# Writing out the FFN loops and pairing the 64-row half block of an adaLN block kernel

## The chip, the cores and the metric

The kernel runs on one core of a Trainium2 chip. The metric is the device time of one execution in microseconds (us). The engines of the core work side by side and wait for each other through semaphores: PE multiplies matrices (its weight loads are listed as PEld), DVE and POOL do elementwise arithmetic, ACT does activations and casts, SP issues DMA transfers.

## What is computed

The input x has 8 batches of 512 tokens with 1024 features. A block of two halves is computed: a masked "attention" product with GELU, and a low-rank FFN, each behind a layer norm that is scaled, shifted and gated by values made from a conditioning vector. The FFN half is where the change lies:

```python
h = layernorm(x) * (1 + cb) + sb
P = h @ U1                                    # 1024 -> 256
H = P @ V1 + b1                               # 256 -> 2 * 2752
act = silu(H[..., :2752]) * H[..., 2752:]
Z = act @ U2                                  # 2752 -> 256
x = x + gb * (Z @ V2 + b2)                    # 256 -> 1024
```

## The kernel before

All products are made in float32r with operands split into a high part and the rest (`_hi`, `_lo`), so that one product is three matmuls: hi by hi, hi by lo, lo by hi (`three`, L490). A matmul has 128 rows of weights, 128 columns of them, and 512 tokens.

The kernel has two stages. The attention stage runs over the batches, with a hardware loop over batches 2 to 6. The FFN stage begins at about 438 us and runs over the 8 batches. Its inner dimension 2752 is cut into 22 blocks (`IB`) of 128 rows, of which the last, block 21, has 64: 21 * 128 + 64 = 2752. It is called the half block here.

Each engine has its own list of instructions, written by hand as a function `batch(b, q, last)`, and the semaphores alone tie the lists together. On each of SP, PE, ACT and DVE batch 0 is written straight, a hardware loop of three turns (`Fori(1, NB // 2)`) holds two batches (1 and 2, 3 and 4, 5 and 6), and batch 7 is written straight again. POOL has a loop of 8 turns (L1396).

Per block i the engines do this. PE makes the gate and the up product (`h_product`, six matmuls each, from `pt` and `v1`; the half block has both in one product of six). ACT makes `act` from the gate by SiLU (L982). DVE multiplies it by up (L1269). ACT casts the product to `act_hi` (L991), and DVE subtracts that to get `act_lo` (`act_lo_part`, L1276). PE then adds block i to z, two halves of 128 columns (r = 0, 1), in PSUM banks 4 and 5 (`z_product`, L778): six matmuls, for r = 0 three and for r = 1 three. For the half block they use 64 rows: 

```python
last = three(bank[:, 4 + r, :], u2_hi[0:w, i, cols], u2_lo[0:w, i, cols],
             act_hi[0:w, slot, :], act_lo[0:w, slot, :], i == 0, i == IB - 1)
```

PE's z product runs two blocks behind its h product. At the end of a batch (L809) PE does: h product 21, z product 19, the gate product of block 0 of the next batch, z products 20 and 21, then 18 matmuls of the next batch's blocks 0 and 1, then the output product with `v2`. Behind z product 21 ACT makes `z_hi` (L1015) and DVE `z_lo` (L1286), for which the output product waits.

Beside that POOL works for the output: it multiplies `v2` by the gate (`gate_v2`, L1379), subtracts `v2_hi`, which ACT casts at blocks 16 to 19 (L998, L1383), and then adds the gated bias to the residual in eight pieces (`bias_x2`, L1393). DVE adds the output product to these (L1295).

The weights of the FFN are brought in as 18 pieces in a ring of three raw buffers; SP loads a piece (`raw_load`), ACT casts it (`weight_hi`, L960), POOL subtracts (`weight_lo`, L1346). The last piece of U2 has a part of 128x256 and the half block's part of 64x256. This is done by 493 us, within batch 0.

Of the kernel before, what the change touches and what calls it, by code (L numbers as in the profile page):

```python
# [34 lines left out]
P = 128  # L35
# [4 lines left out]
def adaln_block(nc, x, w1, w2t, b2, mask, u1, v1, u2, v2, b1_main, b1_tail, b2f, ct, wmod, out):  # L40
# [37 lines left out]
    with ExitStack() as ctx:  # L78
# [163 lines left out]
        w_hi_ready = sem("w_hi_ready")  # L242
        w_ready = sem("w_ready")
        pt_in = [sem("pt_in0"), sem("pt_in1")]
        gate_done = sem("gate_done")
# [64 lines left out]
        for q, (a, e) in enumerate(GROUPS):  # L310
# [12 lines left out]
            if rest:  # L323
                parts.append((u2[a + full * P:e, :].rearrange("(i p) r -> p i r", i=1), rest, 1, R, full * R,
                              u2_hi[0:rest, i0 + full:i0 + full + 1, :],
                              u2_lo[0:rest, i0 + full:i0 + full + 1, :]))
            pieces.append(parts)
            piece_of["u2", q] = len(pieces)
        PIECES = len(pieces)

        def raw_part(slot, part):
            _, rows, blocks, n, off, _, _ = part
            return raw[0:rows, slot, off:off + blocks * n].rearrange("p (k n) -> p k n", k=blocks)

# [14 lines left out]
        def _(sp):  # L349
# [130 lines left out]
            batch(0, 0, False)  # L480
            with sp.Fori(1, NB // 2) as i:
                batch(i * 2 - 1, 1, False)
                batch(i * 2, 0, False)
# [5 lines left out]
        def _(pe):  # L489
# [288 lines left out]
            def z_product(b, q, i):  # L778
                pe.wait_ge(act_lo_ready, b * IB + i + 1)
                if i % 4 == 0:  # L780
                    pe.wait_ge(w_ready, piece_of["u2", i // 4])
                if at_start(b, i == 0):
                    pe.wait_ge(gb_ready, 1)
                elif i == 0:
                    pe.wait_ge(z_lo_ready, b * 2)
                w = width[i]
                slot = (q * IB + i) % 4
                for r in range(RB):
                    cols = slice(r * P, (r + 1) * P)
                    last = three(bank[:, 4 + r, :], u2_hi[0:w, i, cols], u2_lo[0:w, i, cols],  # L790
                                 act_hi[0:w, slot, :], act_lo[0:w, slot, :], i == 0, i == IB - 1)
                last.then_inc(z_step, 1)
# [49 lines left out]
            batch(0, 0, False)  # L842
            with pe.Fori(1, NB // 2) as i:
                batch(i * 2 - 1, 1, False)
# [5 lines left out]
        def _(ae):  # L850
# [134 lines left out]
            def act_hi_part(b, q, i):  # L985
# [3 lines left out]
                if not at_start(b, i < 4):  # L989
                    ae.wait_ge(z_step, b * IB + max(i - 3, 0))  # L990
                nc.scalar.activation(act_hi[0:w, slot, :], act[0:w, i % 2, :], ACT.Copy).then_inc(act_hi_ready, 1)  # L991

# [25 lines left out]
            batch(0, 0, False)  # L1018
            with ae.Fori(1, NB // 2) as i:
                batch(i * 2 - 1, 1, False)  # L1020
# [5 lines left out]
        def _(dve):  # L1026
# [245 lines left out]
            def act_lo_part(b, q, i):  # L1272
                w = width[i]
                slot = (q * IB + i) % 4
                dve.wait_ge(act_hi_ready, b * IB + i + 1)
                nc.vector.tensor_tensor(act_lo[0:w, slot, :], act[0:w, i % 2, :], act_hi[0:w, slot, :],  # L1276
                                        ALU.subtract).then_inc(act_lo_ready, 1)
# [26 lines left out]
            batch(0, 0, False)  # L1304
            with dve.Fori(1, NB // 2) as i:
                batch(i * 2 - 1, 1, False)
# [5 lines left out]
        def _(pool):  # L1312
# [33 lines left out]
            def weight_lo(m):  # L1346
                for n, part in enumerate(pieces[m]):

                    pool.wait_ge(w_hi_ready, sum(len(p) for p in pieces[:m]) + n + 1)
                    last = nc.gpsimd.tensor_tensor(part[6], raw_part(m % 3, part), part[5], ALU.subtract)  # L1350
                last.then_inc(w_ready, 1)


# [41 lines left out]

            with pool.Fori(0, NB) as b:  # L1396
                gate_v2(b)
# [46 lines left out]
```

## Time and profile before

| What | Value |
|---|---|
| Time, median of 3 runs | 1254.88 us (1254.66 to 1256.98) |
| The profiled execution's own time | 1254.12 us |
| Its span, first to last instruction | 1252.3 us |
| PE busy | 1193.5 us, 95% |
| DVE busy | 672.5 us, 54% |
| ACT busy | 402.4 us, 32% |
| POOL busy | 320.1 us, 26% |
| Mean granted TensorE clock | 0.989 |

A matmul's listed duration (0.39 us) is longer than the distance to the next (0.23 us), because matmuls are pipelined; the distance between starts is what counts. In the rows below, a bracket behind an instruction is the time that its engine sat idle before it, and what ended that wait; "issue" is idle time in which the profile shows nothing that was waited for. Instructions of one line that follow each other without a gap are merged into one row with a count (x2). The granted clock is given as a share: 1.00 is 2.4 GHz, 0.50 is 1.2 GHz.

### The profile page before, as it was taken

The numbers are of one execution on the slowest core, as the hardware profiler recorded it, in microseconds if no ns is written. First come the engines' busy times: TensorE is split into PE (matmuls) and PEld (weight loads), VectorE is DVE, ScalarE is ACT, GpSimd is POOL, SyncE is SP. The second block draws the span as 40 slices with busy tenths as digits, with TensorE's granted clock in tenths as the row PEclk, the third lists the DMA queues.
The fourth block names the chain that finished last, engine by engine and source line by source line (L and its number), as shares of the span: only waits on it lengthen the run. The fifth ranks groups of instructions, "written<-read, shape, count | busy, mean of one in ns | idle before, by whom it ended". The sixth has DMA issues, their size and how long they took to land.

```text
span 1252.3 us, 15955 instructions
## 1 busy us (share of the span) xinstructions
PE 1193.5 (95%) x5617; PEld 952.4 (76%) x5617; DVE 672.5 (54%) x1041; ACT 402.4 (32%) x675; POOL 320.1 (26%) x256
## 2 busy tenths in 40 slices
PE   7877999999999899999999999999999999999997
PEld 4445678877786678788888878878877888887885
DVE  0838699999996544543543443353353354345344
ACT  0122334344343364413322313322331332232331
POOL 0023221332323175600420240060060042024014
PEclk9999899999999899999999999999999999999999
DMA  9796635535448464250141042024015013104101
GB/s 344 289 379 243 260 142 195 231 140 223 168 176 301 155 187 170 68 168 1 51 137 49 17 140 80 1 91 144 1 68 169 1 51 135 51 16 140 47 1 68
DMA packets 54064, 165.79 MB, mean 132 GB/s; under 512 B 4976, under 2 KB 9456, under 8 KB 51952
## 3 DMA queue, kind: packets, MB, share of 16 engines
q1 hardware_dynamic: 54000, 164.86, 36.3%
q8 instruction: 49, 0.80, 0.3%
q14 instruction: 15, 0.12, 0.0%
HBM read 122.84 MB, written 42.01 MB: 132 GB/s over the span
## 4 chain that ended last, share of the span: by engine, by line
PE 84%; DVE 8%; DMA 3%; issue 2%; ACT 1%; SPq 1%; POOL 1%; DVEq 0%; ACTq 0%
PE bank L492 26%; PE bank L494 25%; PE bank L493 25%; PE bank L562 4%; DVE nrm L1054 2%; PE bank L658 2%; DMA x<-in_x 2%; PE bank L527 1%; DVE bn L1212 1%; DMA wm_sb<-in_wmod 1%; DVE h_lo L1155 1%; DVE bn L1044 1%; POOL g L1330 1%; DVE xr L1207 1%; ACT h_hi L875 0%
## 5 line engine op out<-in xcount | busy, mean ns | idle before, releaser
L1269 DVE SCALAR_TENSOR_TENSOR act<-bank,b_sb,act 128x512 f32<-128x512 f32 (+1 forms) x176 | 132.0, 750 | 393.3 <-PE bank L494 378.0
L982 ACT ACTIVATE act<-bank,b_sb 128x512 f32<-128x512 f32 (+1 forms) x176 | 121.2, 689 | 516.8 <-PE bank L494 511.8
L492 PE MATMUL bank<-pt,v_hi 128*128 128x512 f32 x688 | 269.4, 392 | 5.9 <-issue 4.4
L493 PE MATMUL bank<-pt,v_hi 128*128 128x512 f32 x688 | 268.4, 390 | 0.0
L494 PE MATMUL bank<-pt,v_lo 128*128 128x512 f32 x688 | 268.4, 390 | 0.0
L1383 POOL TENSOR_TENSOR v_lo<-v2g,v_hi 128x512 fp32r<-128x512 f32 x32 | 41.4, 1294 | 567.8 <-ACT v_hi L998 567.8
L1276 DVE TENSOR_TENSOR act_lo<-act,act_hi 128x512 fp32r<-128x512 f32 (+1 forms) x176 | 172.7, 985 | 0.0
L492 PEld LDWEIGHTS bank<-pt,v_hi 128*128 128x128 f32 x688 | 129.4, 188 | 36.4 <-issue 7.7
L494 PEld LDWEIGHTS bank<-pt,v_lo 128*128 128x128 f32 x688 | 129.5, 188 | 26.9
L493 PEld LDWEIGHTS bank<-pt,v_hi 128*128 128x128 f32 x688 | 129.4, 188 | 26.8
L492 PE MATMUL bank<-act_hi,u_hi 128*128 128x512 f32 (+1 forms) x352 | 139.3, 396 | 1.5 <-DVE act_lo L1276 1.3
L494 PE MATMUL bank<-act_hi,u_lo 128*128 128x512 f32 (+1 forms) x352 | 137.1, 389 | 0.0
L493 PE MATMUL bank<-act_lo,u_hi 128*128 128x512 f32 (+1 forms) x352 | 137.1, 389 | 0.0
L875 ACT ACTIVATE h_hi<-bank,now 128x512 fp32r<-128x512 f32 x128 | 84.6, 686 | 112.8 <-PE bank L562 112.7
L991 ACT ACTIVATE act_hi<-act 128x512 fp32r<-128x512 f32 (+1 forms) x176 | 109.7, 623 | 3.3 <-DVE act L1269 3.3
L1155 DVE SCALAR_TENSOR_TENSOR h_lo<-bank,now,h_hi 128x512 fp32r<-128x512 f32 x128 | 92.8, 746 | 32.7 <-ACT h_hi L875 32.3
L1393 POOL TENSOR_TENSOR x2t<-gbb_bc,x2t 128x512 f32<-128x512 f32 x64 | 94.6, 1511 | 0.0
L1330 POOL TENSOR_TENSOR g<-g,now_ga 128x512 f32<-128x512 f32 x64 | 74.7, 1176 | 71.2 <-ACT g L880 62.0
L492 PEld LDWEIGHTS bank<-act_hi,u_hi 128*128 128x128 f32 (+1 forms) x352 | 66.1, 188 | 22.5 <-DVE act_lo L1276 9.5
L562 PE MATMUL bank<-ident,nrm 128*128 128x128 f32 x480 | 70.7, 280 | 12.9 <-DVE nrm L1054 9.1
L494 PEld LDWEIGHTS bank<-act_hi,u_lo 128*128 128x128 f32 (+1 forms) x352 | 66.0, 188 | 13.9
L493 PEld LDWEIGHTS bank<-act_lo,u_hi 128*128 128x128 f32 (+1 forms) x352 | 66.1, 188 | 13.1
(114 smaller groups left out, 1571.6 us busy)
## 6 DMA issues: line engine op xcount, KB each, us to landing
wm_sb<-in_wmod SPq DMA_DIRECT2D x10, 2048.0 KB, 12.3
xr<-in_x SPq DMA_DIRECT2D x16, 1024.0 KB, 6.8
x_dram<-xr SPq DMA_DIRECT2D x16, 1024.0 KB, 4.3
x2t<-x_dram SPq DMA_DIRECT2D x32, 512.0 KB, 4.0
out<-x2t SPq DMA_DIRECT2D x32, 512.0 KB, 4.7
xs<-in_x SPq DMA_DIRECT2D x7, 2048.0 KB, 8.0
pt_dram<-pt_st SPq DMA_DIRECT2D x8, 1024.0 KB, 3.9
pt<-pt_dram SPq DMA_DIRECT2D x8, 1024.0 KB, 6.8
```

What stands on the lines that cost most here:

```text
L492: nc.tensor.matmul(acc, s_hi, m_hi, start=start, stop=False)
L493: nc.tensor.matmul(acc, s_hi, m_lo, start=False, stop=False)
L494: return nc.tensor.matmul(acc, s_lo, m_hi, start=False, stop=stop)
L562: last = nc.tensor.transpose(bank[:, 2 + k % 2, n * P:(n + 1) * P], src[:, n, k * P:(k + 1) * P], ident[:])
L875: nc.scalar.activation(h_hi[:, k, :], bank[:, 2 + k % 2, :], ACT.Copy, scale=scale[:, k:k + 1]).then_inc(hi_ready, 1)
L982: nc.scalar.activation(act[0:w, i % 2, :], bank[0:w, i % 2, :], ACT.Silu, bias=b1_sb[0:w, i, 0:1]).then_inc(silu_done, 1)
L991: nc.scalar.activation(act_hi[0:w, slot, :], act[0:w, i % 2, :], ACT.Copy).then_inc(act_hi_ready, 1)
L1155: nc.vector.scalar_tensor_tensor(h_lo[:, k, :], bank[:, 2 + k % 2, :], scale[:, k:k + 1], h_hi[:, k, :], ALU.mult, ALU.subtract).then_inc( ...
L1269: nc.vector.scalar_tensor_tensor(act[0:w, i % 2, :], up, b1_sb[0:w, i, 1:2], act[0:w, i % 2, :], ALU.add, ALU.mult).then_inc(act_done, 1)
L1276: nc.vector.tensor_tensor(act_lo[0:w, slot, :], act[0:w, i % 2, :], act_hi[0:w, slot, :], ALU.subtract).then_inc(act_lo_ready, 1)
L1330: nc.gpsimd.tensor_tensor(g[:, t, :], g[:, t, :], now_ga[:, t:t + 1].to_broadcast([P, TOK]), ALU.mult).then_inc(g_ready, 1)
L1393: nc.gpsimd.tensor_tensor(half, gbb2_bc[:, h * HALF:(h + 1) * HALF], half, ALU.add).then_inc(x2_biased, 1)
```

## The change

Two things change, both in the FFN stage.

The loops over the FFN batches of SP, PE, ACT, DVE and POOL are written out: a Python loop in place of `Fori`. The loops of the attention stage stay.

The half block's z product is issued as three pairs. For r = 0 it uses rows 0 to 63 of the array as before, for r = 1 rows 64 to 127, and the two stand next to each other for each of the three terms. For this U2's half block for r = 1 is loaded to rows 64 to 127 (two pieces of 64x128 in place of one of 64x256), and `act_hi` and `act_lo` of the half block are written twice, to rows 64 to 127 first and then to rows 0 to 63; the signal comes from the second. POOL subtracts the weights of rows 64 to 127 behind waits of its own (`half_lo_ready`).

```diff
             if rest:
-                parts.append((u2[a + full * P:e, :].rearrange("(i p) r -> p i r", i=1), rest, 1, R, full * R,
-                              u2_hi[0:rest, i0 + full:i0 + full + 1, :],
-                              u2_lo[0:rest, i0 + full:i0 + full + 1, :]))
+                for r in range(RB):
+                    cols, rows = slice(r * P, (r + 1) * P), slice(r * rest, (r + 1) * rest)
+                    parts.append((u2[a + full * P:e, cols].rearrange("(i p) r -> p i r", i=1), rows, 1, P, full * R,
+                                  u2_hi[rows, i0 + full:i0 + full + 1, cols],
+                                  u2_lo[rows, i0 + full:i0 + full + 1, cols]))
...
-            with sp.Fori(1, NB // 2) as i:
+            for i in range(1, NB // 2):
                 batch(i * 2 - 1, 1, False)
                 batch(i * 2, 0, False)
...
                 w = width[i]
                 slot = (q * IB + i) % 4
-                for r in range(RB):
-                    cols = slice(r * P, (r + 1) * P)
-                    last = three(bank[:, 4 + r, :], u2_hi[0:w, i, cols], u2_lo[0:w, i, cols],
-                                 act_hi[0:w, slot, :], act_lo[0:w, slot, :], i == 0, i == IB - 1)
+                if w == P:
+                    for r in range(RB):
+                        cols = slice(r * P, (r + 1) * P)
+                        last = three(bank[:, 4 + r, :], u2_hi[:, i, cols], u2_lo[:, i, cols],
+                                     act_hi[:, slot, :], act_lo[:, slot, :], i == 0, False)
+                else:
+                    terms = ((u2_hi, act_hi), (u2_hi, act_lo), (u2_lo, act_hi))
+                    for t, (weight, moving) in enumerate(terms):
+                        for r in range(RB):
+                            rows = slice(r * w, (r + 1) * w)
+                            last = nc.tensor.matmul(bank[:, 4 + r, :], weight[rows, i, r * P:(r + 1) * P],
+                                                    moving[rows, slot, :], start=False, stop=t == len(terms) - 1)
                 last.then_inc(z_step, 1)
...
-            with pe.Fori(1, NB // 2) as i:
+            for i in range(1, NB // 2):
...
+                if w < P:
+                    nc.scalar.activation(act_hi[w:P, slot, :], act[0:w, i % 2, :], ACT.Copy)
                 nc.scalar.activation(act_hi[0:w, slot, :], act[0:w, i % 2, :], ACT.Copy).then_inc(act_hi_ready, 1)
...
-            with ae.Fori(1, NB // 2) as i:
+            for i in range(1, NB // 2):
...
                 dve.wait_ge(act_hi_ready, b * IB + i + 1)
+                if w < P:
+                    nc.vector.tensor_tensor(act_lo[w:P, slot, :], act[0:w, i % 2, :], act_hi[0:w, slot, :],
+                                            ALU.subtract)
                 nc.vector.tensor_tensor(act_lo[0:w, slot, :], act[0:w, i % 2, :], act_hi[0:w, slot, :],
                                         ALU.subtract).then_inc(act_lo_ready, 1)
...
-            with dve.Fori(1, NB // 2) as i:
+            for i in range(1, NB // 2):
...
                     pool.wait_ge(w_hi_ready, sum(len(p) for p in pieces[:m]) + n + 1)
+                    if not isinstance(part[1], int) and part[1].start:
+                        pool.wait_ge(w_ready, m)
+                        pool.wait_ge(half_lo_ready, n)
                     last = nc.gpsimd.tensor_tensor(part[6], raw_part(m % 3, part), part[5], ALU.subtract)
+                    if m == HALF_PIECE and n < len(pieces[m]) - 1:
+                        last.then_inc(half_lo_ready, 1)
                 last.then_inc(w_ready, 1)
+                if m == HALF_PIECE:
+                    pool.wait_ge(w_ready, m + 1)
...
-            with pool.Fori(0, NB) as b:
+            for b in range(NB):
                 gate_v2(b)
                 bias_x2(b)
```

What this does to the order of instructions is seen at three places. The first is PE's list at the half block, between z product 20 and the first product of the next batch. Names read output<-moving,weights; `u_hi` and `u_lo` are U2's parts. Before (batch 0):

```order
L492 MATMUL bank<-act_hi,u_hi 128x512
L493 MATMUL bank<-act_lo,u_hi 128x512
L494 MATMUL bank<-act_hi,u_lo 128x512
L492 MATMUL bank<-act_hi,u_hi 128x512
L493 MATMUL bank<-act_lo,u_hi 128x512
L494 MATMUL bank<-act_hi,u_lo 128x512
L492 MATMUL bank<-pt,v_hi 128x512
```

These are the six matmuls of the half block (two per column half and term) and the first of the next product. Now, from the last of z product 20 on:

```order
L500 MATMUL bank<-act_hi,u_lo 128x512
L804 MATMUL bank<-act_hi,u_hi 128x512 x2
L804 MATMUL bank<-act_lo,u_hi 128x512 x2
L804 MATMUL bank<-act_hi,u_lo 128x512 x2
L498 MATMUL bank<-pt,v_hi 128x512
```

The six stand term by term now, the two column halves of a term next to each other. The second place is DVE's list, from the multiplication of the half block to z_lo. Before:

```order
L1269 SCALAR_TENSOR_TENSOR act<-bank,b_sb,act 64x512
L1276 TENSOR_TENSOR act_lo<-act,act_hi 128x512
L1276 TENSOR_TENSOR act_lo<-act,act_hi 64x512
L1286 TENSOR_TENSOR z_lo<-bank,z_hi 128x512 x2
L1269 SCALAR_TENSOR_TENSOR act<-bank,b_sb,act 128x512
```

Now:

```order
L1285 SCALAR_TENSOR_TENSOR act<-bank,b_sb,act 64x512
L1295 TENSOR_TENSOR act_lo<-act,act_hi 128x512
L1293 TENSOR_TENSOR act_lo<-act,act_hi 64x512
L1295 TENSOR_TENSOR act_lo<-act,act_hi 64x512
L1305 TENSOR_TENSOR z_lo<-bank,z_hi 128x512 x2
L1285 SCALAR_TENSOR_TENSOR act<-bank,b_sb,act 128x512
```

One subtraction of 64 rows stands ahead of the one that PE waits for. The third place is PE's list at the end of the loop's second batch (2, 4 or 6). Before:

```order
L492 MATMUL bank<-v_hi,z_hi 128x512
L493 MATMUL bank<-v_lo,z_hi 128x512
L494 MATMUL bank<-v_hi,z_lo 128x512
L843 REGISTER_ALU
L843 COMPARE_AND_BRANCH
L492 MATMUL bank<-pt,v_hi 128x512
```

The branch goes back to the loop's first product, or on to batch 7. Now, at the end of batch 2:

```order
L498 MATMUL bank<-v_hi,z_hi 128x512
L499 MATMUL bank<-v_lo,z_hi 128x512
L500 MATMUL bank<-v_hi,z_lo 128x512
L498 MATMUL bank<-pt,v_hi 128x512
L499 MATMUL bank<-pt,v_hi 128x512
```

The branch is gone, and the next batch's product follows the output product.

## Rows read from the trace of the kernel before

**Rows 1.** Page, part 1: busy us (share of the span) xinstructions.

```profile
PE 1193.5 (95%) x5617; PEld 952.4 (76%) x5617; DVE 672.5 (54%) x1041; ACT 402.4 (32%) x675; POOL 320.1 (26%) x256
```

**Rows 2.** Timeline of PE, batch 0: start us, us, engine, what [idle <-releaser].

```profile
525.69 0.40 PE L494 MATMUL bank<-act_hi,u_lo 128*128 128x512 f32 x1
526.12 0.49 PE L492 MATMUL bank<-act_hi,u_hi 64*128 64x512 f32 x1
526.45 0.39 PE L493 MATMUL bank<-act_lo,u_hi 64*128 64x512 f32 x1
526.46 0.18 PEld L494 LDWEIGHTS bank<-act_hi,u_lo 64*128 64x128 f32 x1
...
527.70 0.50 PE L492 MATMUL bank<-pt,v_hi 128*128 128x512 f32 x1
```

**Rows 3.** Timeline of PEld: first weight load of four half blocks.

```profile
726.40 0.18 PEld L492 LDWEIGHTS bank<-act_hi,u_hi 64*128 64x128 f32 x1 [0.47 <-DVE act_lo L1276]
...
829.14 0.18 PEld L492 LDWEIGHTS bank<-act_hi,u_hi 64*128 64x128 f32 x1 [0.47 <-DVE act_lo L1276]
...
929.29 0.18 PEld L492 LDWEIGHTS bank<-act_hi,u_hi 64*128 64x128 f32 x1 [0.47 <-DVE act_lo L1276]
...
1033.44 0.18 PEld L492 LDWEIGHTS bank<-act_hi,u_hi 64*128 64x128 f32 x1 [0.47 <-DVE act_lo L1276]
```

**Rows 4.** Timelines of ACT, DVE and POOL, each alone, batch 0.

```profile
523.30 0.63 ACT L991 ACTIVATE act_hi<-act 64x512 fp32r<-64x512 f32 x1 [0.37 <-DVE act L1269]
...
523.18 1.19 DVE L1276 TENSOR_TENSOR act_lo<-act,act_hi 128x512 fp32r<-128x512 f32 x1
524.29 1.77 DVE L1276 TENSOR_TENSOR act_lo<-act,act_hi 64x512 fp32r<-64x512 f32 x1
...
523.79 1.73 POOL L1393 TENSOR_TENSOR x2t<-gbb_bc,x2t 128x512 f32<-128x512 f32 x1
525.48 1.73 POOL L1393 TENSOR_TENSOR x2t<-gbb_bc,x2t 128x512 f32<-128x512 f32 x1
```

**Rows 5.** Timeline of PE at three joints: loop entry, two back edges.

```profile
542.79 0.39 PE L492 MATMUL bank<-pt,v_hi 128*128 128x512 f32 x1
...
745.52 0.49 PE L492 MATMUL bank<-pt,v_hi 128*128 128x512 f32 x1 [2.27 <-issue]
...
948.22 0.49 PE L492 MATMUL bank<-pt,v_hi 128*128 128x512 f32 x1 [2.10 <-issue]
```

**Rows 6.** Busy time by stretch: from:to, length, busy us (count) by engine, PEclk, DMA.

```profile
741.00:748.00 7.00, 4.73 (x21) 3.56 (x21) 2.25 (x4) 0.79 (x2) 0.00 (x0) 1.00 0.69 221
...
949.30:952.70 3.40, 3.40 (x10) 2.63 (x9) 0.00 (x0) 1.21 (x2) 0.00 (x0) 0.50 0.63 241
...
1150.00:1252.00 102.00, 95.25 (x416) 77.38 (x415) 41.46 (x52) 27.95 (x47) 16.91 (x12) 1.00 0.14 48
```

**Rows 7.** Timelines of POOL and ACT; POOL by line (busy, mean ns).

```profile
490.68 1.87 POOL L1350 TENSOR_TENSOR u_lo<-raw,u_hi 128x256 fp32r<-128x256 f32 x2 [2.48 <-ACT u_hi L960]
...
502.43 0.62 ACT L998 ACTIVATE v_hi<-v2g 128x512 fp32r<-128x512 f32 x1
...
L1379 POOL TENSOR_TENSOR v2g<-v2g,gb_bc 128x512 f32<-128x512 f32 x32 | 40.3, 1286 | 0.0
```

**Rows 8.** DVE by line and form (busy, mean ns); a row of its timeline.

```profile
L1276 DVE TENSOR_TENSOR act_lo<-act,act_hi 128x512 fp32r<-128x512 f32 x168 | 159.1, 947 | 0.0
...
L1276 DVE TENSOR_TENSOR act_lo<-act,act_hi 64x512 fp32r<-64x512 f32 x8 | 14.1, 1768 | 0.0
...
495.19 2.89 DVE L1276 TENSOR_TENSOR act_lo<-act,act_hi 128x512 fp32r<-128x512 f32 x1
```

**Rows 9.** PE by line and form: busy us, mean ns of one.

```profile
L527 PE MATMUL bank<-wm_sb,c_pad 128*32 128x512 f32 x160 | 20.4, 639 | 6.9 <-issue 5.7 <-DMA wm_sb<-in_wmod 1.2
```

**Rows 10.** Timeline of PE, last batch: its two longer gaps.

```profile
1232.02 0.50 PE L492 MATMUL bank<-act_hi,u_hi 128*128 128x512 f32 x1 [1.29 <-DVE act_lo L1276]
...
1237.38 0.50 PE L492 MATMUL bank<-v_hi,z_hi 128*128 128x512 f32 x1 [2.01 <-DVE z_lo L1286]
```

More of the change, by code:

```diff
@@ L243, in adaln_block @@
         w_ready = sem("w_ready")
+        half_lo_ready = sem("half_lo_ready")
         pt_in = [sem("pt_in0"), sem("pt_in1")]
@@ L329, in adaln_block @@
         PIECES = len(pieces)
+        HALF_PIECE = piece_of["u2", len(GROUPS) - 1] - 1
         def raw_part(slot, part):
             _, rows, blocks, n, off, _, _ = part
-            return raw[0:rows, slot, off:off + blocks * n].rearrange("p (k n) -> p k n", k=blocks)
+            if isinstance(rows, int):
+                rows = slice(0, rows)
+            return raw[rows, slot, off:off + blocks * n].rearrange("p (k n) -> p k n", k=blocks)
         raw_count = []
```

## The prediction

> **What bounds the kernel now.** I read the page first. PE is busy for 95% of the span [rows 1], so a gain or a loss counts only if it changes when PE issues matmuls. The change touches the FFN stage alone (438 to 1252 us), so I read PE's timeline there next. Its matmuls of 512 columns follow each other every 0.23 us, and in each of the eight batches that beat breaks at the same place, the half block (block 21, 64 rows): between the last matmul of block 20 and the first of block 21 lie 0.43 us in place of 0.23 [rows 2]. All eight batches name DVE's act_lo as what ended that wait (four of the eight are shown) [rows 3]. Third, I read the timelines of DVE, POOL and ACT just ahead of it. The act_lo of the half block ends at 524.29 + 1.77 = 526.06, and PE's first matmul stands 0.06 us behind that [rows 2, 4]. So the half block is the one place of a batch where PE has no slack: whatever comes before that act_lo's end is paid by PE in full, eight times. Fourth, the batch pitch: from half block to half block it is 100.15 us, but 102.74 from 726.40 to 829.14 and 104.15 from 929.29 to 1033.44 [rows 3]. These are the two back edges of the loop.
>
> **The loops.** At both back edges PE sits idle and the trace shows nothing that it waits for: 2.27 and 2.10 us, called issue [rows 5]. Where straight code enters the loop (542.79) there is no gap, and batch 0, written straight, keeps the beat, so code without a jump costs PE nothing here [rows 5]. Behind the second gap the granted clock is 0.50 for 3.4 us, half of 2.4 GHz, in which matmuls take twice their time: 3.4 / 2 = 1.7 us by the clock, 1.6 by the pitches (104.15 - 102.74 = 1.4, plus 0.2 by which the first gap was longer) [rows 3, 6]. Written out, both jumps are gone: (102.74 - 100.15) + (104.15 - 100.15) = **6.6 us gained** against this execution, of which 5.0 are stall and 1.6 the clock. The loops of the other four engines cost nothing to remove: their work at the joints runs beside PE's.
>
> **Weights of the half block.** They now come in two pieces of 64x128 instead of one of 64x256: a DMA, a cast and a subtraction more, and POOL's new waits, all in batch 0. POOL's subtractions for this group end at 490.68 + 1.87 = 492.55, its gating of v2 stands right behind them, four operations of 1.29, to about 497.7, and ACT casts the first result at 502.43 [rows 7]. The additions are at most as much as both pieces of before took on POOL together, 1.87, so nearly 5 us of slack cover them: I cost them at nothing. Without that cover it would be up to 1.9 us, once.
>
> **The copies for the second row half.** Both act_hi and act_lo of the half block must now also stand in rows 64 to 127: one more ACT cast and one more DVE subtraction, the new one first. ACT: 523.30 + 0.63 = 523.93 moves to about 524.5, another cast later. DVE is busy with act_lo of block 20 until 523.18 + 1.19 = 524.37, and what it then waits for is not ACT but POOL [rows 4]. The rows show it: POOL's addition of 523.79 ends at 525.52, and the DVE instruction issued at 524.29 ends 0.54 us after that; POOL's next, issued at 525.48, ends at 527.21, 1.15 us after the DVE one [rows 4]. One of the two stands still while the other runs, and they take turns. The eight half-block act_lo have a mean of 1768 ns against 947 for all others [rows 8], so this is so in every batch. Of all act_lo that met POOL, 62 waited for one operation of it and one for two (495.19, 2.89 us) [rows 8].
> Now the sum for one batch. The first copy (rows 64 to 127) is issued at about 524.6, still inside POOL's turn, and ends at 526.06, where today the only one ends. Then POOL, waiting since 525.48, has its turn until 527.21. The second copy ends 0.54 later, at 527.75, and PE starts at 527.80 in place of 526.12: **1.69 us lost**. Bounds: 0.54 if DVE goes twice in a row, and 1.69 + 1.15 + 0.54 if it lost a turn as at 495.19. I take the turn, since eight pairs of consecutive act_lo (blocks 20 and 21) had a POOL operation between them and none had not.
> On this one point the Trainium skill, "VectorE: DVE Perf Modes", section "Two Vector instructions with no wait between them", has a rule: a Vector instruction whose output starts in another quadrant of partitions than that of the one before is held until that one has finished. By it the second copy (output at partition 0, behind one at 64) would be issued only at 526.06, not 0.08 us ahead as the row of 524.29 is, and the turn would go to POOL the more surely. No row of this trace has such a pair; the sum stays as it is.
>
> **The row pairs.** Today block 21 takes PE from 526.12 to the next 128-row matmul at 527.70, 1.58 us: a first step of 0.33, four of 0.23, and what is left, 0.32 [rows 2]. If the two matmuls of a pair, in different rows of the array and different banks, run at the same time, three steps are left: 0.33 + 0.23 + 0.32 = 0.88, **0.70 us gained**. That PE does overlap matmuls on different parts of its array is seen in the modulation products: 160 of them, each on one of four column groups of 32, have a mean of 639 ns and yet fill 20.4 us together, where one after the other they would need 102 [rows 9]. Bounds: 0 (no overlap for row groups) and 0.70; I take 0.70, as the nearest row shows full overlap. The extra steps at both ends of the block (0.33, 0.32) are paid today already.
>
> **Sum of the half block.** 1.69 - 0.70 = 0.99 us lost per batch, times 8 = **7.9 us**. Behind it z_hi, z_lo and the output product move with PE; in the first seven batches 18 matmuls (4.1 us) cover the z chain, and in the last the chain moves by the same 0.99.
>
> **The clock.** PE now idles some 1.9 us ahead of each half block. From the first half block on, the trace has four gaps of over a microsecond: 2.27, 2.10, 1.29 and 2.01 us; one of them, the 2.10, was followed by half clock, while the stretches with the others show 1.00 [rows 5, 6, 10]. The seven new gaps that stand alone are shorter than three of these, and I count none of them. In the last batch the new gap of 1.9 and the old one of 2.0 stand only 0.9 us apart, and no row of this stage shows two so close; I count one stretch of half clock there, 1.6 us. Bounds: none, and eight.
>
> **Sum.** The profiled execution took 1254.12 us (span 1252.3 and 1.8 around it). 1254.12 - 6.6 + 7.9 + 1.6 = 1257.0. The median of the runs, 1254.88, lies 0.76 above the profiled execution; the same change on it gives **1257.8 us**, 0.23% above. A measurement of this kernel tells about 0.2% (2.5 us) from no change.
>
> **Rivals.**
> 1. Faster: the second copy follows the first without POOL between. Then PE loses 0.54 and gains 0.70, and the half block is worth 8 x 0.16 = 1.3 us: 1254.88 - 6.6 - 1.3 = 1247.0. It decides below a delay of 0.70 + 6.6 / 8 = 1.5 us per batch. For it: the second copy waits for no semaphore. Against it: the eight pairs and 62 of 63. Chance 0.10.
> 2. The pairs do not overlap: 8 x 0.70 = 5.6 more, 1263.4. Against it: the column groups. For it: no row has row groups. Chance 0.10.
> 3. Weight loads hold the pairs up: each load would wait for the matmul in its own rows to end, twice 0.18 per block, 8 x 0.36 = 2.9 more, 1260.7. The rows speak against it: the load of 526.46 runs beside the matmul of 526.45 in the same 64 rows [rows 2]. It is a rule of the Trainium skill, "TensorE: Matmul & The Clock Gate", section "Part 3: Packing small matmuls — row/col tiling", which says that weight loads overlap with running matmuls only where the row group differs; by that rule it would be 1260.7, and the trace disagrees for a single row group. Chance 0.05.
> 4. The lone gaps drop the clock as well: from three stretches on, 1261 to 1269. Chance 0.08.
> 5. The loops' stall stays, because straight code is fetched no faster: 5.0 us more, 1262.8. Against it: 542.79. Chance 0.02.
>
> **How the numbers follow.** The forecast has 0.65: with no stretch of half clock 1256.2, with one 1257.8, with two 1259.4, each give or take 1 us, because the before execution's own clock differs from run to run. About 0.31 of the 0.65 lies within 0.2% of 1254.88 (up to 1257.4), 0.32 above, 0.02 below. With the rivals: faster 0.12, same 0.31, slower 0.57. The range of 8 in 10 leaves out rival 1 and the upper part of rival 4: 1254 to 1263.6. The forecast's own range is 1255 to 1260.5.
>
> **What will show it.** Right: no issue gap on PE at the joints of batches 2 and 4; two 64x512 act_lo per batch, one POOL addition between them; PE idle 1.9 us ahead of the pairs, named by act_lo; pairs whose matmuls start almost together, 0.9 us from the first to the next 128-row matmul; batch pitch 101.1. Wrong: pairs 0.23 apart (rival 2), a DVE pair without POOL between (rival 1), a clock of 0.5 behind most half blocks (rival 4).

## The result, and the profile after

The changed kernel takes 1260.72 us (median of 8 runs, 1258.51 to 1262.87), the kernel before 1254.8 in the runs beside it: a ratio of 1.0044, 95% interval 1.0031 to 1.0057. It is slower by 0.44%, as forecast in sign, and 2.9 us above the 1257.8 that was predicted: within the range of 8 in 10 (1254 to 1263.6), and 0.2 us above the upper end of the forecast's own range (1255 to 1260.5).

The profiled execution took 1262.61 us (span 1260.8, mean granted clock 0.982, against 1254.12, 1252.3 and 0.989 before). It lies in the upper part of the runs. They fall into two groups: 1258.5 to 1259.5 at a mean clock of 0.985 to 0.986, and 1261.9 to 1262.9 at 0.982.

Part 1 of the page of the changed kernel answers to [rows 1] (busy us, share of the span, number of instructions).

```profile
PE 1194.1 (95%) x5617; PEld 953.3 (76%) x5617; DVE 683.7 (54%) x1049; ACT 407.3 (32%) x684; POOL 324.8 (26%) x257
```

PE does the same 5617 matmuls. DVE has 8 instructions more and ACT 9. About half of DVE's 11.2 us more is the copies' own work, by the 0.69 us that one takes with POOL held back (shown below), and about half is time in which they stand still. This page doesn't tell why the kernel got slower; the half block does. The timeline of PE in batch 0 answers to [rows 2] (start, us, engine, what, and in brackets the idle time ahead of it with what ended it):

```profile
525.33 0.39 PE L500 MATMUL bank<-act_hi,u_lo 128*128 128x512 f32 x1
...
527.43 0.50 PE L804 MATMUL bank<-act_hi,u_hi 64*128 64x512 f32 x2 [1.71 <-DVE act_lo L1295]
527.77 0.40 PE L804 MATMUL bank<-act_lo,u_hi 64*128 64x512 f32 x2
528.01 0.39 PE L804 MATMUL bank<-act_hi,u_lo 64*128 64x512 f32 x2
528.33 0.50 PE L498 MATMUL bank<-pt,v_hi 128*128 128x512 f32 x1
```

Between the start of block 20's last matmul and that of the first pair lie 2.10 us, where 0.43 were before. Gaps of PE are given from start to start here, if nothing else is said; the idle time in the bracket, 1.71 us, is shorter by the listed duration of a matmul. Each x2 row is one pair, both matmuls in one row of 0.39 to 0.50 us; from the first pair to the next 128-row matmul are 0.89 us, where 1.58 were. The timelines of ACT, DVE and POOL at the same place, each alone, answer to [rows 4]:

```profile
523.59 0.63 ACT L1007 ACTIVATE act_hi<-act 64x512 fp32r<-64x512 f32 x1
...
522.84 1.17 DVE L1295 TENSOR_TENSOR act_lo<-act,act_hi 128x512 fp32r<-128x512 f32 x1
524.26 1.46 DVE L1293 TENSOR_TENSOR act_lo<-act,act_hi 64x512 fp32r<-64x512 f32 x1 [0.24 <-ACT act_hi L1007]
525.73 1.65 DVE L1295 TENSOR_TENSOR act_lo<-act,act_hi 64x512 fp32r<-64x512 f32 x1
...
523.43 1.74 POOL L1419 TENSOR_TENSOR x2t<-gbb_bc,x2t 128x512 f32<-128x512 f32 x1
525.13 1.70 POOL L1419 TENSOR_TENSOR x2t<-gbb_bc,x2t 128x512 f32<-128x512 f32 x1
```

The three ends to read are 525.17, 526.83 and 527.38. The first copy (L1293) is issued at 524.26, in POOL's turn; POOL's addition ends at 525.17, and the copy 0.55 later, at 525.72. POOL's next addition, issued at 525.13, then has its turn until 526.83, and the second copy, issued at 525.73, ends 0.55 after that, at 527.38. PE starts 0.05 later. DVE's groups by line and form show that all eight batches have both long subtractions (busy us, mean ns):

```profile
L1295 DVE TENSOR_TENSOR act_lo<-act,act_hi 64x512 fp32r<-64x512 f32 x8 | 13.2, 1652 | 0.1
L1293 DVE TENSOR_TENSOR act_lo<-act,act_hi 64x512 fp32r<-64x512 f32 x8 | 11.7, 1458 | 1.9 <-ACT act_hi L1007 1.9
```

The waits of PE (us in total, times, longest) now begin with that wait, while the "issue" wait of L492 with its two gaps [rows 5] is gone:

```profile
PE bank L804 <- DVE act_lo L1295: 13.7, 8, 1.7
...
PE bank L498 <- DVE z_lo L1305: 2.0, 1, 2.0
```

The joint after batch 2, where 2.27 us of issue stood, is the last matmul of the output product followed 0.23 us later by the next batch's first:

```profile
748.63 0.39 PE L500 MATMUL bank<-v_hi,z_lo 128*128 128x512 f32 x1
748.86 0.39 PE L498 MATMUL bank<-pt,v_hi 128*128 128x512 f32 x1
```

Last, the clock. The timeline of PEld gives the starts of the half blocks, as [rows 3] did; three of them:

```profile
630.17 0.19 PEld L804 LDWEIGHTS bank<-act_hi,u_hi 64*128 64x128 f32 x2 [2.14 <-DVE act_lo L1295]
...
1036.25 0.19 PEld L804 LDWEIGHTS bank<-act_hi,u_hi 64*128 64x128 f32 x2 [2.14 <-DVE act_lo L1295]
...
1139.02 0.19 PEld L804 LDWEIGHTS bank<-act_hi,u_hi 64*128 64x128 f32 x2 [2.14 <-DVE act_lo L1295]
```

With the others (732.87, 834.00, 935.14, 1240.13), the pitch is 101.12 us where the clock stays up, which is the 100.15 of before and 0.97. It is 102.7 behind 527.43, 630.17 and 1036.25. The busy times by stretch say why, as in [rows 6] (from:to, length, busy us (count) of PE, PEld, DVE, ACT and POOL, PEclk, DMA):

```profile
528.80:532.20 3.40, 3.40 (x10) 2.65 (x9) 2.04 (x3) 0.72 (x2) 3.40 (x4) 0.50 0.40 154
631.20:634.60 3.40, 3.40 (x9) 2.62 (x10) 1.97 (x3) 1.06 (x2) 3.40 (x4) 0.50 0.49 154
735.00:738.40 3.40, 3.40 (x16) 2.82 (x15) 1.45 (x3) 1.21 (x2) 3.40 (x4) 1.00 0.44 147
...
1037.40:1040.80 3.40, 3.40 (x9) 2.62 (x9) 2.04 (x3) 0.95 (x2) 3.40 (x3) 0.50 0.44 154
...
1242.20:1249.00 6.80, 5.89 (x14) 4.65 (x15) 1.91 (x4) 0.02 (x1) 0.00 (x0) 0.50 0.00 0
```

Behind three of the seven gaps that stand alone, 3.4 us ran at half clock (9 or 10 matmuls in place of 16); behind the other four, that of 732.87 (the row from 735.00) among them, the clock stayed at 1.00. In the last batch 6.8 us ran at half.

So the 8.49 us between the two profiled executions are, by the starts of the half blocks: 0.36 less in what lies before the first half block, its new gap left out; 8 x 0.97 = 7.8 more at the half blocks; 6.6 less at the joints; 3 x 1.6 = 4.8 more for three stretches at half clock; and 2.75 more for the last batch's stretch (from the last half block to the end 20.69 us, before 18.63; without the 0.69 that the pairs gain there it would be 2.75 longer). Together these are 8.4.

### The profile page after: what moved, and what is told of

It is laid out like the page before. It is cut to its first block, busy times and chain, and to the rows that moved or that the text cites. A ratio compares the mean times of both kernels' runs of the same rounds, so it can differ in the third digit from the quotient of the medians.

```text
span 1260.8 us, 15161 instructions
## 1 busy us (share of the span) xinstructions
PE 1194.1 (95%) x5617; PEld 953.3 (76%) x5617; DVE 683.7 (54%) x1049; ACT 407.3 (32%) x684; POOL 324.8 (26%) x257
## 4 chain that ended last, share of the span: by engine, by line
PE 81%; DVE 10%; ACT 2%; issue 2%; DMA 2%; SPq 1%; POOL 1%; DVEq 0%; ACTq 0%
PE bank L498 24%; PE bank L500 24%; PE bank L499 24%; PE bank L568 4%; DVE nrm L1070 2%; PE bank L664 2%; DMA x<-in_x 2%; PE bank L533 2%; DVE bn L1228 1%; DVE act_lo L1295 1%; DVE h_lo L1171 1%; DVE act_lo L1293 1%; DVE bn L1060 1%; DMA wm_sb<-in_wmod 1%; POOL g L1349 1%
## 5 line engine op out<-in xcount | busy, mean ns | idle before, releaser
L498 PE MATMUL bank<-act_hi,u_hi 128*128 128x512 f32 x336 | 132.1, 393 | 1.3 <-DVE act_lo L1295 1.3
L500 PE MATMUL bank<-act_hi,u_lo 128*128 128x512 f32 x336 | 130.8, 389 | 0.0
L499 PE MATMUL bank<-act_lo,u_hi 128*128 128x512 f32 x336 | 130.8, 389 | 0.0
L1419 POOL TENSOR_TENSOR x2t<-gbb_bc,x2t 128x512 f32<-128x512 f32 x64 | 98.0, 1567 | 0.0
L498 PEld LDWEIGHTS bank<-act_hi,u_hi 128*128 128x128 f32 x336 | 63.0, 188 | 18.4 <-DVE act_lo L1295 5.9
L568 PEld LDWEIGHTS bank<-ident,nrm 128*128 128x128 f32 x480 | 57.3, 145 | 24.7 <-DVE h_lo L1171 8.7
L498 PE MATMUL bank<-h_hi,attn_hi 128*128 128x512 f32 x176 | 73.2, 416 | 2.5 <-DVE mod_sum L1133 2.2
```

The lines of the kernel that those rows point to most:

```text
L498: nc.tensor.matmul(acc, s_hi, m_hi, start=start, stop=False)
L499: nc.tensor.matmul(acc, s_hi, m_lo, start=False, stop=False)
L500: return nc.tensor.matmul(acc, s_lo, m_hi, start=False, stop=stop)
L568: last = nc.tensor.transpose(bank[:, 2 + k % 2, n * P:(n + 1) * P], src[:, n, k * P:(k + 1) * P], ident[:])
L1419: nc.gpsimd.tensor_tensor(half, gbb2_bc[:, h * HALF:(h + 1) * HALF], half, ALU.add).then_inc(x2_biased, 1)
```

## The experiments

The theory: the loops are worth what their back edges cost; the pairs overlap; the second copy of act_lo costs 1.67 us because POOL takes a turn between the two copies; and PE's gap of 2.1 us lets the clock drop. The rivals: the parts are not worth that by themselves; the gap comes from something else that the pairs need (their row switch, their loads); the length of the gap sets how often the clock drops.

**The two parts alone.** The loops written out in the kernel before, nothing else:

```diff
-            with pe.Fori(1, NB // 2) as i:
+            for i in range(1, NB // 2):
```

(and so on SP, ACT, DVE and POOL).

> The loops of the FFN stage alone are written out on all five engines; the half block stays as before. Theory (loops are worth the 5.0 us of stall at two back edges, and the stretch of half clock behind one of them): 1248.2 to 1249.8 us against 1254.8, no issue gap on PE at the joints, batch pitch 100.15 throughout. Rival (the stall moves to the fetch of straight code): about 1254.8.

Measured: 1246.9 us (1246.45 to 1247.52), a ratio of 0.9933 (0.9919 to 0.9946), 1.3 us below the expected range. The pitch of the half blocks is 100.13 to 100.16 at all seven joints, the gap ahead of them 0.43 at most, and no stretch at half clock is left among the batches. The profiled execution (1246.90) is 7.2 us below that of before: 6.6 from the back edges and 0.65 in front of the first half block, whose place differs from trace to trace. The medians are 8.4 us apart, since only one of the nine runs of before beside this one was faster than its profiled execution. The whole gain is there, and writing out the loops has no price.

Only PE's loop written out, the other four kept:

> Of the kernel before, PE's FFN loop alone is written out; SP, ACT, DVE and POOL keep theirs. Theory (only PE's own back edge stood on the path): the time of all loops written out, 1246.9, within 1 us. Rival (the other engines' back edges stand right behind and take PE's place): between 1248 and 1255.3 us.

Measured: 1247.55 us, 0.9939 (0.9924 to 0.9954), pitch 100.15. PE's timeline at the joint after batch 2:

```profile
741.63 0.39 PE L494 MATMUL bank<-v_hi,z_lo 128*128 128x512 f32 x1
741.86 0.39 PE L492 MATMUL bank<-pt,v_hi 128*128 128x512 f32 x1
```

The beat of 0.23 us goes on. The gain is that of PE's branch, within the runs' spread. The Trainium skill, "Runtime: NRT & Kernel Launch", section "Instruction fetch mechanics", has the rule for it: a taken branch to code that isn't among the instructions at hand has to fetch that code before the engine goes on. The traces agree: 2.27 and 2.10 us of idle PE with the branch; none without. The pages also count the instruction blocks that were fetched. Writing out PE's loop, and nothing else, took five off queue q8 (its line in part 3 of the page, number and MB, before and then with PE's loop written out), while the other instruction queue, q14, stayed at 15:

```profile
q8 instruction: 49, 0.80, 0.3%
...
q8 instruction: 44, 0.72, 0.2%
```

The pairs alone, with all loops kept:

```diff
-            for i in range(1, NB // 2):
+            with pe.Fori(1, NB // 2) as i:
```

(and so on the other engines of the changed kernel).

> The row pairs and their copies alone; all FFN loops stay as before. Theory (each batch loses 1.67 us to the second subtraction, which waits for a turn of POOL, and gains 0.69 by the pairs; the longer gap drops the clock in some batches at 1.6 us each): 1254.8 + 7.8 + three to five stretches = 1267 to 1271 us, pitch 101.1 in the batches without a back edge or a clock stretch. Rival (clock stretches have nothing to do with the gap): 1262.6.

Measured: 1265.15 us, 1.0078 (1.0063 to 1.0093), some 2 us below the expected range. The waits of PE hold both costs, and the stretch behind the first back edge runs at half clock:

```profile
PE bank L804 <- DVE act_lo L1295: 13.6, 8, 1.7
...
PE bank L498 <- issue: 4.6, 2, 2.3
```

```profile
750.40:753.80 3.40, 3.40 (x9) 2.62 (x9) 0.00 (x0) 1.20 (x2) 0.00 (x0) 0.50 0.69 249
```

Of the lone gaps at the half blocks one of seven (that of 527.40) is followed by half clock here, where the changed kernel has three of seven with the same gap of 2.1 us. So the parts are not quite additive: 8.4 us gained by the loops and 9.9 lost by the pairs would leave 1.5 us, and the two together lose 5.5 to 5.9. The 4 us between are the size of two or three stretches; in the two profiled executions the changed kernel has two lone stretches more.

**What the gap comes from.** The changed kernel without the two copies (its second column half is then made from what these rows held before):

```diff
-                if w < P:
-                    nc.vector.tensor_tensor(act_lo[w:P, slot, :], act[0:w, i % 2, :], act_hi[0:w, slot, :],
-                                            ALU.subtract)
```

(and ACT's in the same way).

> The changed kernel without the two copies to rows 64 to 127 (act_hi by ACT, act_lo by DVE); the second column half of the half block is then computed from what these rows held before. Theory (the copies alone make the loss): the gap ahead of the pairs is 0.43 us between matmul starts as before the change, pairs gain 0.69 in each batch, loops 5.0 and up to 1.6: 1254.8 - 5.0 - 5.5 = 1244.3, down to 1242.7 us, and no half clock in the batches but the last. Rival (the pairs' row mode itself makes PE wait): a gap of 2 us stays and the time stays near 1260.

Measured: 1242.73 us, 0.9893 (0.9878 to 0.9911). The gap is 0.43 again and the pitch 99.47, which is the 100.15 of the loops alone less 0.68. The pairs by themselves gain what they should; the copies take it away.

The changed kernel with POOL held back: it makes the fifth of its eight additions only when the half block's act_lo is done.

```diff
+                    if m == 4:
+                        pool.wait_ge(act_lo_ready, b * IB + IB)
                     nc.gpsimd.tensor_tensor(half, gbb2_bc[:, h * HALF:(h + 1) * HALF], half,
```

> The changed kernel with one wait more: POOL begins the fifth of its eight bias additions only when the half block's act_lo is done, so that DVE's three last subtractions of a batch run without POOL. Theory (the loss is POOL's turn between the two copies): both copies take 0.55 to 0.7 us each, the gap ahead of the pairs shrinks from 2.1 us between matmul starts to 0.4 or less, and the time is 1254.8 - 5.0 - 5.5 - up to 1.6 for the small waits that go as well, and up to 1.6 of clock: 1241 to 1244.5 us. Rival (a second subtraction and cast cost that much by themselves): near 1260.

Measured: 1242.36 us, 0.9896 (0.9881 to 0.9911), in the expected range. The timelines of DVE and POOL in batch 0:

```profile
523.54 0.69 DVE L1293 TENSOR_TENSOR act_lo<-act,act_hi 64x512 fp32r<-64x512 f32 x1 [0.74 <-ACT act_hi L1007]
524.24 0.68 DVE L1295 TENSOR_TENSOR act_lo<-act,act_hi 64x512 fp32r<-64x512 f32 x1
...
525.07 3.79 POOL L1421 TENSOR_TENSOR x2t<-gbb_bc,x2t 128x512 f32<-128x512 f32 x3 [3.58 <-DVE act_lo L1295]
```

The same two copies, with POOL silent, take 0.69 and 0.68 us instead of 1.46 and 1.65. The gap falls from 2.10 to 0.60 (0.4 or less was expected; PE still waits for the second copy), the pitch from 101.12 to 99.38, and behind the seven lone half blocks no stretch at half clock is left. The 18.4 us gained on the changed kernel are 8 x 1.74 = 13.9 and some 4.5 that fit the clock. Of the 1.74, 1.50 lie in the gap; the rest is mostly a small wait of PE for block 20's act_lo, two steps of 0.32 and 0.34 in place of 0.23, which the hold takes away as well. The copies' price was POOL's turn, not the copies; and the pairs by themselves don't make the clock fall at the lone half blocks, since without the long gap it stays up there.

The hold without the pairs, to see what the pairs are worth when POOL is out of the way (the kernel before, its loops written out, and the same wait):

```diff
-            with pool.Fori(0, NB) as b:
+            for b in range(NB):
...
+                    if m == 4:
+                        pool.wait_ge(act_lo_ready, b * IB + IB)
```

> The loops written out and POOL's wait of the run before (fifth bias addition only behind the half block's act_lo), but the half block as six matmuls in 64 rows, without pairs and copies. Theory (POOL's turn also delays the one act_lo of the kernel before, but PE sees only 0.1 to 0.3 us of it per batch, so the pairs are worth 0.69 less the 0.2 that their copies still cost): 1246.9 less 8 x 0.1 to 0.3 = 1244.5 to 1246 us, 2 to 4 us above the pairs with the wait. Rival (the wait does the work and the pairs nothing): 1242.4, the same as with the pairs.

Measured: 1245.7 us, 0.9927 (0.9914 to 0.9941), pitch 99.80, gap 0.32. Against it the pairs with the hold gain 0.42 per batch, 3.3 us in all. They gain 0.69 and give 0.28 back, because PE waits 0.60 rather than 0.32 for the second copy.

**The order of the pairs.** With the hold, the pair that needs act_lo last (the second and the third pair change places), and PE's wait for act_lo in front of that pair alone:

```diff
-                pe.wait_ge(act_lo_ready, b * IB + i + 1)
+                pe.wait_ge(act_lo_ready if width[i] == P else act_hi_ready, b * IB + i + 1)
...
-                    terms = ((u2_hi, act_hi), (u2_hi, act_lo), (u2_lo, act_hi))
+                    terms = ((u2_hi, act_hi), (u2_lo, act_hi), (u2_hi, act_lo))
                     for t, (weight, moving) in enumerate(terms):
+                        if moving is act_lo:
+                            pe.wait_ge(act_lo_ready, b * IB + i + 1)
```

> The changed kernel with POOL's wait and with the act_lo pair as the last of the three: PE starts the half block when act_hi is there, and waits for act_lo only ahead of the third pair. Theory (what is left of the gap, 0.6 us between starts, is the wait for the second act_lo copy, and two pairs cover it): 0.43 or less between starts, pitch 99.0 to 99.2, 1242.4 less 1.5 to 3 = 1239.4 to 1241 us. Rival (the gap is the change to 64-row mode and stays): 1242.4.

Measured: 1240.06 us (1238.03 to 1241.58), 0.9881 (0.9865 to 0.9897), gap 0.32, pitch 99.10: the 0.28 are back. It is 1.2% faster than the kernel before and 1.6% faster than the changed one, the best of all that ran.

The same order without the hold, in the changed kernel (it is the second and the third pair that change places, where the expectation says the first and the third):

```diff
-                    terms = ((u2_hi, act_hi), (u2_hi, act_lo), (u2_lo, act_hi))
+                    terms = ((u2_hi, act_hi), (u2_lo, act_hi), (u2_hi, act_lo))
                     for t, (weight, moving) in enumerate(terms):
+                        if moving is act_lo:
+                            pe.wait_ge(act_lo_ready, b * IB + i + 1)
```

> The changed kernel with the first and the third row pair changed places: the pair that reads act_lo and its copy comes last of the three (its stop follows), the pair that needs the output row act_hi comes first, and nothing is done about POOL's turn between the two copies, which still takes 1.67 us. Theory (the gap is POOL's turn, and 64-row pairs that need no late copy can run beside it): the two pairs that don't need the second copy, 0.56 us by the starts of the changed kernel's pairs (528.327 less 527.772), run before the gap, which falls from 2.10 to about 1.5 us and no longer lies in front of the whole half block; 8 x 0.56 = 4.5 us less than the changed kernel's 1260.7: 1256.2, and up to 1250 where the half-clock stretches behind the gap go too, since none stood behind a gap of 0.6 us. Rival (the pairs' order doesn't matter, since the first of them waits for act_hi, which lands as late): 1260 and a gap of 2.1 us.

Measured: 1252.01 us (1250.61 to 1253.86), 0.9975 (0.9964 to 0.9987). PE's timeline in batch 0:

```profile
524.59 0.50 PE L806 MATMUL bank<-act_hi,u_hi 64*128 64x512 f32 x2
524.93 0.40 PE L806 MATMUL bank<-act_hi,u_lo 64*128 64x512 f32 x2
526.38 0.50 PE L806 MATMUL bank<-act_lo,u_hi 64*128 64x512 f32 x2 [1.05 <-DVE act_lo L1297]
526.80 0.50 PE L498 MATMUL bank<-pt,v_hi 128*128 128x512 f32 x1
```

Two pairs run ahead of the gap, which is 1.45 us from start to start. The pitch is 100.70, 0.42 less than in the changed kernel rather than the expected 0.56: the pair behind the gap is followed by a step of 0.42 (526.38 to 526.80), where the third of three pairs has 0.32. That makes 8 x 0.42 = 3.4 of the 8.7 us gained on the changed kernel; the other 5 fit the clock: behind none of the seven lone gaps of 1.45 us did it drop, and one stretch of 3.4 us is left in the last batch. The rival (the order of the pairs doesn't matter) is out.

**What the clock goes by.** The changed kernel with a third subtraction between the two copies, of 64x128 into a buffer that nobody reads:

```diff
+                    nc.vector.tensor_tensor(spare[w:P, :], act[0:w, i % 2, 0:P], act_hi[0:w, slot, 0:P],
+                                            ALU.subtract)
```

> The changed kernel with a third DVE subtraction of the half block, 64 rows by 128 columns into a spare buffer, between the two copies. Theory (each further DVE instruction costs a turn of POOL, and the clock drops the more often the longer the gap): the third one lasts 1.3 us of which 0.2 are its own, the gap ahead of the pairs grows from 2.1 to 3.4 us between matmul starts, pitch 102.5 without clock, half clock behind most or all of the eight half blocks: 1260.7 + 11 + 4 to 8 = 1275 to 1280 us. Rival (a small instruction costs its own 0.2 us): 1262 us. Rival on the clock (as many stretches as with the shorter gap): 1271.5.

Measured: 1268.75 us, 1.0118 (1.0101 to 1.0135), 6 us and more below what was expected. DVE's timeline in batch 0:

```profile
523.41 1.46 DVE L1294 TENSOR_TENSOR act_lo<-act,act_hi 64x512 fp32r<-64x512 f32 x1 [0.24 <-ACT act_hi L1008]
524.79 1.34 DVE L1296 TENSOR_TENSOR spare<-act,act_hi 64x128 fp32r<-64x128 f32 x1
526.15 1.65 DVE L1298 TENSOR_TENSOR act_lo<-act,act_hi 64x512 fp32r<-64x512 f32 x1
```

The part on POOL held: a subtraction of a quarter of the size takes 1.34 us, since it too waits for a POOL operation, and the gap becomes 3.37. The part on the clock did not. I had expected the longer gap to bring more stretches at half clock, and it brought fewer: one of the seven lone gaps (the two rows are those behind the first and the second).

```profile
527.70:531.10 3.40, 3.25 (x10) 2.21 (x11) 1.02 (x3) 1.09 (x2) 3.40 (x3) 0.50 0.40 154
631.70:635.10 3.40, 3.40 (x17) 2.58 (x18) 1.77 (x3) 1.08 (x2) 3.40 (x3) 1.00 0.41 154
```

So I formed another theory: not the length of a gap but its place in time. To test it, the same kernel with four matmuls more in each batch, which leave the gap as it is and change the pitch:

```diff
+                    for _ in range(4 if m == 0 else 0):
+                        nc.tensor.matmul(bank[:, 6, :], z_hi[:, 0, toks], v2_hi[:, 0, cols], start=True, stop=True)
```

> The kernel with a third subtraction between the two copies, and four matmuls more in each batch ahead of the output product, whose result the next accumulation's start overwrites. Nothing else differs from the run with the third subtraction alone (1268.75, gap 3.37 us, pitch 102.40, one lone half-clock stretch among the first seven gaps). Four matmuls at 0.227 us make the pitch 103.3 us and the time 8 x 0.91 = 7.3 us more: 1276. Theory A (how many of the gaps are followed by a half-clock stretch is set by the length of the gap alone): again one lone stretch, 1276. Theory B (it is set by where in time a gap falls, so another pitch gives another number): the number differs from one, 3 to 6 lone stretches of 1.6 us, 1279 to 1284; or none, 1274. A third possibility is that the number varies from execution to execution of one kernel, and then the runs of this kernel spread by multiples of 1.6 us.

Measured: 1281.69 us (1280.11 to 1281.94), 1.0202 (1.0177 to 1.0227). The gap is 3.36 as before, the pitch where the clock stays up 103.30, the expected 0.9 more. The busy times behind five of the seven lone gaps:

```profile
529.60:533.00 3.40, 3.33 (x10) 2.29 (x11) 1.02 (x3) 1.09 (x2) 3.40 (x3) 0.50 0.47 154
635.40:638.80 3.40, 3.40 (x10) 2.72 (x9) 1.74 (x3) 1.09 (x2) 3.40 (x4) 0.50 0.34 104
739.50:742.90 3.40, 3.40 (x17) 2.54 (x18) 1.88 (x3) 1.09 (x2) 3.40 (x3) 1.00 0.40 154
843.60:847.00 3.40, 3.40 (x10) 2.73 (x9) 1.76 (x3) 1.08 (x2) 3.40 (x4) 0.50 0.29 113
...
1051.80:1055.20 3.40, 3.40 (x10) 2.73 (x9) 1.78 (x3) 1.09 (x2) 3.40 (x4) 0.51 0.36 130
```

Four of seven, where the run without the four matmuls had one. The four runs lie 4 to 6 us above the 1276 that the length alone would give. So the length of the gap alone doesn't set how often the clock drops; already within one trace equal gaps had either outcome.

That the longer pitch is what changed the number is less sure. The expectation's third possibility, that the number varies from execution to execution of one kernel, is not out. The eight runs of the changed kernel lie in two groups 3 us apart, and of the four runs with the third subtraction alone three took 1268.2 to 1269.1 us at a mean clock of 0.985 and one 1272.21 at 0.982. With the 7.3 us of the four matmuls taken off, the runs here start at 1272.8, so that the two kernels' runs stay apart by 0.6 us only, with four runs each and one trace each. All this fits the place in time; no run moves a gap in time and nothing else, and the cause stays open.

## Why the prediction was right, and where it was off

By its own steps, against the profiled execution:

| Term | Predicted, us | Measured, us |
|---|---|---|
| Back edges, with the stretch behind the second | -6.6 | -6.6 |
| Second copy behind POOL's turn | 8 x 1.69 | 8 x 1.67 |
| Pairs | 8 x -0.70 | 8 x -0.69 |
| Weights of the half block | 0 | none seen |
| Clock | +1.6 | 3 x 1.6 + 2.75 = +7.6 |
| Ahead of the first half block, beside the copy | 0 | -0.4 |
| Sum on 1254.12 | 1257.0 | 1262.61 |

- **The loops.** Right in place and size. Both joints lost their gap, PE's loop alone gives it, and the loops alone are worth the 6.6 in the trace.
- **The second copy.** Right in cause and size, and the step that decided the sign. The chain that the prediction wrote down (first copy in POOL's turn, POOL's next addition, second copy 0.54 behind it) is what DVE and POOL did in all eight batches. The first copy alone was issued earlier than predicted, at 524.26 rather than 524.6, which changed nothing, since it fell into the same turn of POOL. The hold on POOL shows it as the cause: it took the two copies from 1.46 and 1.65 to 0.69 and 0.68 us. Rival 1, two copies in a row, did not come.
- **The rule on held instructions.** On the Trainium skill's "VectorE: DVE Perf Modes", section "Two Vector instructions with no wait between them": the second copy, whose output starts in another quadrant, was issued at 525.73, when the first had ended (525.72), while in [rows 4] the next act_lo was issued 0.08 us ahead of the end. The trace agrees with the rule. It did not change the sum, as the prediction said.
- **The pairs.** Right. The two matmuls of a pair lie in one row; 0.89 us against the 0.88 worked out. Rivals 2 and 3 are out: from pair to pair lie 0.33 and 0.23 us and to the next matmul 0.32, as worked out, which leaves no place for a hold by the loads (0.36 in all).
- **The weights.** POOL's last subtraction of this group ends at 492.10 + 0.46 = 492.56, before at 492.55 [rows 7]:

```profile
490.33 1.60 POOL L1372 TENSOR_TENSOR u_lo<-raw,u_hi 128x256 fp32r<-128x256 f32 x2 [2.48 <-ACT u_hi L974]
492.10 0.46 POOL L1372 TENSOR_TENSOR u_lo<-raw,u_hi 64x128 fp32r<-64x128 f32 x1 [0.17 <-POOL u_lo L1372]
```

- **The clock.** This is the term that was mis-sized: it was put at 1.6 us and measured 7.6 in the profiled execution. The prediction counted the seven lone gaps as none, because of four gaps of over a microsecond in the trace of before only one had half clock behind it, and three of the four were longer in idle time than the new ones (1.71). Three of the seven were followed by half clock, 4.8 us; and the last batch's stretch cost 2.75 rather than 1.6, since it lasted 6.8 us. The reason given for that stretch, the new gap close to the old one, fits its length and not its presence: of the eight traces whose half blocks have no gap of 2 us, five (PE's loop alone, no copies, the hold with and without pairs, the new order without the hold) have 3.4 us at half clock in the last batch, and three (before, the loops alone, the hold with the new order) have none; all four with such a gap have 6.8 us there. The reasoning from longer gaps to shorter ones was the wrong step: it took for granted that a shorter gap is safer, and equal gaps of 2.10 us with and without a drop in one trace, and the two kernels with a third subtraction, show that the length alone doesn't decide. One in four of the gaps of before had dropped the clock, and one in four of seven would have been 1.75 stretches more, 2.8 us: 1260.6. That this lies near the median of 1260.72 is luck, since the executions themselves lie above and below it in two groups.
- **Rival 4** (three lone stretches or more, 1261 to 1269) is what the profiled execution did. The runs at 1258.5 to 1259.5, with their higher mean clock, fit about two stretches fewer, 3.2 us, but none of them has a trace. The median lies between the forecast's 1259.4 for two stretches and rival 4, just above the forecast's own range: the sign came from the copies, which were understood, and how close the number came depends on the clock, which was not.

## What to carry to other kernels

A subtraction that costs DVE 0.69 us alone cost PE 1.67, because it stood between two operations of POOL: before adding a short operation to the chain on which the busiest engine waits, read whether the row ahead of it is stretched by another engine, and price the addition by that turn. Where such a chain exists, hold the other engine back for the moment (one wait on POOL: 18.4 us), and put last what needs the late operand. Price a new gap of the matrix engine with both outcomes of the clock, since a stretch at half clock cost 1.6 us and came behind three of seven equal gaps of 2.1 us.

## What the runs showed of the hardware that was not expected

- Equal gaps of PE have unequal outcomes. Behind lone gaps of 0.6 us or less, and of 1.45, no half clock followed in any of the profiled executions (the half blocks of the first seven batches); behind 2.1 us it followed in 3 of 7 and 1 of 7, behind 3.37 us in 1 of 7 and 4 of 7.
- Into the half block and out of it PE's steps are 0.32 us in place of 0.23, each followed by one of 0.33, with pairs as with single matmuls, and also where the first pair needs act_hi alone (the hold with the new order). That the change between 128 and 64 rows makes them is likely and not isolated: block 20, without a change of rows, shows the same two steps where it waits a little for act_lo. A single pair between a gap and a 128-row matmul is followed by a step of 0.42.
- DVE and POOL take turns at the half block, in all eight batches: with two subtractions in a row one POOL operation ran between them, with three, two, even where the middle one was a quarter as large.
